# Two scatter rounds of GpSimd moved behind the last step of an attention, with another order of the rounds left over

## What was changed

GpSimd runs no round in steps 29 and 31 (`WITHOUT`). Twenty rounds are left for steps 10 to 31, and twelve come from step 32 on, in steps 32 to 43; the order of these twelve is new. The signal for groups 0 to 5 is still given one round behind round (5, 3), that is `(SOON - 1, 3)`.

```diff
-    FIRST = 2 * GT + 2
-    in_order = [(q, k) for q in range(NG) for k in range(m.K)][:NT - FIRST]
-    rounds = in_order + [(NG - 3, 2), (NG - 2, 0), (NG - 3, 3), (NG - 2, 1), (NG - 1, 0), (NG - 2, 2), (NG - 1, 1),
-                         (NG - 2, 3), (NG - 1, 2), (NG - 1, 3)]
+    FIRST, WITHOUT = 2 * GT + 2, (NT - 3, NT - 1)
+    in_order = [(q, k) for q in range(NG) for k in range(m.K)][:NT - FIRST - len(WITHOUT)]
+    rounds = in_order + [(NG - 3, 0), (NG - 3, 1), (NG - 2, 0), (NG - 3, 2), (NG - 2, 1), (NG - 3, 3), (NG - 2, 2),
+                         (NG - 1, 0), (NG - 2, 3), (NG - 1, 1), (NG - 1, 2), (NG - 1, 3)]
+    round_steps = [r for r in range(FIRST, FIRST + len(rounds) + len(WITHOUT)) if r not in WITHOUT]
...
-            if 0 <= r - FIRST < len(rounds):
-                q, k = rounds[r - FIRST]
-                rt.scatter(pool, it, q, xf[:, q % XF, :, :], k, r - FIRST, gdone,
+            if r in round_steps:
+                turn = round_steps.index(r)
+                q, k = rounds[turn]
+                rt.scatter(pool, it, q, xf[:, q % XF, :, :], k, turn, gdone,
                            (lambda: delta_deviation(it, NT - 1)) if r == NT else None)
...
-        for r in range(FIRST + len(rounds)):
+        for r in range(round_steps[-1] + 1):
...
-            if r - FIRST == rounds.index((SOON - 1, 3)) + 1:
+            if r == round_steps[rounds.index((SOON - 1, 3)) + 1]:
                 rt.wait_landed(pool, range(SOON - 2, SOON))
                 pool.sem_inc(tb.landed, SOON)
```

## What the kernel has to compute

```python
x = x + _L0_xattn_ref(_layernorm(x, axis=-1), ctx_2048, ...)
x = x + _L0_ffn_ref(_layernorm(x, axis=-1), ...)           # 16 experts, 2 per token
x = x + _L1_xattn_ref(_layernorm(x, axis=-1), ctx_2048, mask_BxS2_ik0, ...)
x = x + _L1_ffn_ref(_layernorm(x, axis=-1), ...)           # 32 experts, 4 per token

# _L1_ffn_ref
logits = x @ gate_w.T + gate_b
topk_logits, topk_idx = jax.lax.top_k(logits, K)
topk_weight = jax.nn.softmax(topk_logits.astype(jnp.float32), axis=-1)
...
xt = x[token of each choice, ordered by expert]
gate = ragged_dot(xt, w_gate, group_sizes) + b_gate[gid]
up = ragged_dot(xt, w_up, group_sizes) + b_up[gid]
outs = ragged_dot((clip(up) + 1) * glu(gate), w_down, group_sizes) + b_down[gid]
y = jnp.sum(outs * topk_weight[..., None], axis=1)
```

## Where the time went without the edit

| | before |
|---|---|
| time, median of 3 runs | 1657.18 us (1657.18 to 1659.89) |
| the profiled execution, its own time | 1656.57 us |
| span of its trace | 1654.6 us |
| PE (TensorE) busy | 1516.9 us, 92% |
| DVE (VectorE) busy | 1335.9 us, 81% |
| ACT (ScalarE) busy | 1117.5 us, 68% |
| POOL (GpSimd) busy | 1065.0 us, 64% |
| scatter into `rows_in`, L1199 on POOL, x192 | 191.6 us busy, mean 998 ns |
| chain that ended last, by engine | PE 74%, issue 8%, POOL 7%, DVE 5%, DMA 4% |

### One profiled run, no edit

How to read it: one execution, slowest core, us unless ns; L and a number is a source line. 1 busy time by engine, 2 the same in 40 slices (tenths; PEclk the granted TensorE clock), 3 DMA queues, 4 the chain that set the end, 5 groups by cost and what they waited for, 6 DMA issues and landing times.

```text
span 1654.6 us, 44338 instructions
## 1 busy us (share of the span) xinstructions
PE 1516.9 (92%) x15008; PEld 1233.5 (75%) x15008; DVE 1335.9 (81%) x2913; ACT 1117.5 (68%) x3561; POOL 1065.0 (64%) x1071
## 2 busy tenths in 40 slices
PE   7999999999999999998997997899997489999968
PEld 6888888888888888886665885566665379999956
DVE  5889999989899998988664455688888668888877
ACT  4888888888888888885332674777664157777710
POOL 4666666666666666665565576546777767766630
PEclk9999999999999999999999998999999589999979
DMA  8411011110000000001222664512224466555448
GB/s 236 147 48 48 25 48 48 48 31 15 21 22 19 14 21 21 22 8 50 112 82 85 183 218 159 148 51 68 82 90 173 175 188 206 192 177 171 137 176 336
DMA packets 105324, 169.55 MB, mean 102 GB/s; under 512 B 18943, under 2 KB 78788, under 8 KB 104720
## 3 DMA queue, kind: packets, MB, share of 16 engines
q1 hardware_dynamic: 80016, 108.71, 21.4%
q0 software_dynamic: 20736, 53.83, 8.6%
q10 hardware_dynamic: 4352, 4.20, 0.7%
HBM read 95.31 MB, written 75.76 MB: 103 GB/s over the span
## 4 chain that ended last, share of the span: by engine, by line
PE 74%; issue 8%; POOL 7%; DVE 5%; DMA 4%; SPq 1%; ACT 1%; POOLq 0%; DVEq 0%; ACTq 0%
PE layers_banks L325 15%; PE layers_banks L296 14%; PE layers_banks L885 10%; PE layers_banks L311 9%; PE layers_banks L896 6%; POOL l_rows_in L1199 4%; PE layers_banks L1298 3%; PE layers_banks L279 3%; PE layers_banks L285 3%; PE layers_banks L873 3%; DMA l_rows_in<-layers_arena,l_routing_group_slots 3%; PE layers_banks L1311 2%; PE layers_banks L2355 1%; PE layers_banks L1065 1%; POOL layers_arena L1488 1%
## 5 line engine op out<-in xcount | busy, mean ns | idle before, releaser
L470 POOL TENSOR_TENSOR w_down<-w_down,layers_arena 128x1024 f32<-128x1024 f32 x256 | 483.4, 1893 | 238.2 <-DVE layers_arena L424 237.1
L391 ACT ACTIVATE w_down<-layers_banks,layers_arena 128x256 f32<-128x256 f32 x1024 | 468.6, 499 | 3.1 <-DVE layers_arena L418 3.1
L429 DVE COPY w_down<-layers_banks 128x1024 f32<-128x1024 f32 x256 | 312.2, 1220 | 41.5 <-PE layers_banks L311 37.9
L418 DVE TENSOR_REDUCE layers_arena<-layers_banks 128x4 f32<-128x1024 f32 x256 | 309.5, 1209 | 29.6 <-PE layers_banks L296 29.5
L1000 POOL DMA_INDIRECT l_by_token<-layers_arena x240 | 241.4, 1006 | 113.1 <-issue 78.0
L296 PE MATMUL layers_banks<-layers_arena 64*128 64x256 f32 x2048 | 281.3, 387 | 2.8 <-ACT w_down L391 2.1
L325 PE MATMUL layers_banks<-w_down,layers_arena 128*64 128x256 f32 x2048 | 249.4, 385 | 1.4 <-DVE w_down L429 1.3
L391 ACT ACTIVATION_READ_ACCUMULATOR w_down<-layers_banks,layers_arena 128x1 f32 x1024 | 239.3, 234 | 0.0
L1199 POOL DMA_INDIRECT l_rows_in<-layers_arena,l_routing_group_slots x192 | 191.6, 998 | 57.6 <-issue 43.8
L311 PEld LDWEIGHTS layers_banks<-ident,w_down 64*128 64x128 f32 x4096 | 169.5, 139 | 77.5 <-issue 71.6
L296 PEld LDWEIGHTS layers_banks<-layers_arena 64*128 64x128 f32 x2048 | 211.0, 190 | 5.6 <-issue 2.7
(11 more groups left out here) (256 smaller groups left out, 2601.7 us busy)
## 6 DMA issues: line engine op xcount, KB each, us to landing
layers_arena<-l_rows_in SPq DMA_DIRECT2D x240, 136.0 KB
weights<-l_by_token SPq DMA_DIRECT2D x32, 512.0 KB, 9.5
layers_arena<-in_ctx SPq DMA_DIRECT2D x64, 128.0 KB, 2.9
layers_arena<-l_by_token SPq DMA_DIRECT2D x32, 256.0 KB, 3.0
weights<-in_w_gu SPq DMA_DIRECT2D x16, 512.0 KB
l_rows_in<-zeros SPq DMA_DIRECT2D x12, 544.0 KB
l_rows_in<-zeros SPq DMA_DIRECT2D x1, 4352.0 KB
x_sb<-in_x SPq DMA_DIRECT2D x32, 128.0 KB, 2.6
```

Of the source, the lines that this page charges most:

```text
L391: last = nc.scalar.activation(prob[:, n % 4, c, :], ps_s[:, n % 2, c, :], ACT.Exp, bias=negmax[:, n % 2, c:c + 1], accum_out=sums[:, n % 2 ...
L418: nc.vector.tensor_reduce(negmax[:, n % 2, :], ps_s[:, n % 2, :, :], AX.X, ALU.max, negate=True).then_inc(max_ready, 1)
L429: nc.vector.tensor_copy(prob_t[:, n // 2 % 2, n % 2, :, :, :].rearrange("p k c (d s) -> p d (k c) s", d=2), ps_t[:, :, :, :].rearrange("p ...
L470: nc.gpsimd.tensor_tensor(prob[:, n % 4, :, :], prob[:, n % 4, :, :], rsum[:, n % 2, :].unsqueeze(2).to_broadcast([P, 4, A_N]), ALU.mult). ...
```

## Measured

The edit hardly moved the run time (+0.37%).

| | before | after |
|---|---|---|
| time, median of 7 runs each | 1657.18 us (1656.79 to 1659.89) | 1665.43 us (1658.93 to 1667.61) |
| ratio, 95% interval | | 1.0037 [1.0023, 1.005] |
| the profiled execution, its own time | 1656.57 us | 1658.93 us |
| span of its trace | 1654.6 us | 1656.9 us |

A forecast was written before the change was run, and what follows sets the result against it. GpSimd was taken to set the pace, its landing signal opening the experts: some 2.5 us saved, six rounds of 33 us more, signal about 9 us late, passed through to the end: 1657.2 + 9 = 1666 us, range 1662 to 1669.

The forecast's parts named there:

- what the two steps without a round give: Steps 29 to 32 of the attention: two rounds fewer on GpSimd, some 2.5 us of the path into the last step saved.
- VectorE's three waits for GpSimd: In steps 29 to 32, before: 1.13, 1.91 and 1.27 us; no more than those 4.3 us could come back.
- the signal, and not the tables, opens the experts after the change: Opening of the experts: signal at 1336.5, about 9 us behind 1327.24; the rival, tables alone counting, would give 1654.7 us.
- before the change the tables and the signal came within a microsecond of each other: Opening of the experts, before: last scatter ends at 1326.51, experts' loads begin at 1327.24, just behind the tables.
- the signal leaves when the round in front of it ends: GpSimd behind the last step: signal taken at 1326.51 before, and behind the seventh round, at 1336.5, after.
- The sum: From the deviation's end at 1303.5, six more rounds, 33 us, put the signal at 1336.5, about 9 us late.
- The pace of the rounds: GpSimd's scatter behind the last step: three rounds take 16.5 us, 5.5 us each, with no gap between them.
- the wait of 3.96 us for the weights of group 6: GpSimd, round of step 33: waited 3.96 us before; after the change it need no longer wait.
- the later end of the scatter is covered: GpSimd during the experts: its scatter ends some 5 us later, which the later experts cover.

## Looking back

### Why the prediction was right in direction and mechanism, and where its size was off

**The main cause.** GpSimd sends the rows to the experts in rounds of four indirect DMAs, and gives the signal that opens the experts when the rows of groups 0 to 5 have landed; the last round of these is called (5, 3). The change makes (5, 3) the sixth and not the third round behind the attention's last step, and with that it makes this signal the last condition for opening the experts. Counted from a row of GpSimd that the change cannot touch (one of its powers, "the deviation", in step 25 of the attention), the signal moved from 72.8 to 82.5 us, SyncE's first load of rows from 78.7 to 84.0 us, 5.3 us later, and the end by 4.5 us; in a second trace of the changed kernel the load and the end moved by 5.3 and 4.2 us. The timed loss is 0.37% [0.23, 0.5], 6.1 us.

Further runs show that this is the cause. With nothing changed in the kernel before but the signal given two rounds later, the first load came 5.1 us later, the end 5.4 us later, and the ratio was 1.0024 [1.001, 1.0039]. With the two steps still left without a round, but the order changed so that (5, 3) is the fifth round behind the last step, the first load was back at 79.0 us; the ratio was 1.0019 [1.0003, 1.0035], because a second, smaller loss then appeared at the experts' output buffers. With ten of these buffers in place of eight, the order alone decides: 1.0038 [1.0024, 1.0052] with the order of the change, 1.0003 [0.999, 1.0016] with (5, 3) as the fifth.

**Right: what the two steps without a round give.** The estimate was some 2.5 us of the path into the last step. The block tables were made 2.6 us earlier (76.9 to 74.3 us behind the deviation in step 25). Two of VectorE's three waits for GpSimd vanished; the one of 1.91 us in step 31 stayed, because the round of step 30 was still there.

**Right: the signal, and not the tables, opens the experts after the change.** SyncE's waits show it: before, GpSimd's signal first and then 4.6 us for the tables; after, a single wait, ended by the signal. So the 2.6 us gained bring nothing. Even with both losses undone the kernel only came back to the time before. No order that was run with the two steps left out lets the signal come ahead of the tables, so whether the 2.6 us can be had at all stays open.

**Wrong: that before the change the tables and the signal came within a microsecond of each other.** The prediction took the signal to leave at 1326.51, when the round in front of it ended. It came at about 1327.24 - 4.6 = 1322.6 us, 4.6 us ahead of the tables. These 4.6 us were slack that the change had to use up before it cost anything.

**Wrong: that the signal leaves when the round in front of it ends.** It stands behind that round in the program, but it is not held until the round is done. In the changed kernel the signal came at about 1330.1 us, while the round in front of it, the seventh, ran on to 1333.97. It came 2.5 us behind the start of the last DMA of (5, 3) at 1327.62; before, 2.6 us behind the start of that DMA at 1319.98. So it follows the landing of (5, 3).

**The sum.** The forecast was that the experts open 1336.5 - 1327.24 = 9 us later; they opened 5.3 us later. The pace of the rounds was right: the end of the seventh was forecast 1336.5 - 1249.83 = 86.7 us behind the deviation of step 25 and measured 1333.97 - 1247.65 = 86.3. The signal, too, moved about as far as forecast, 9.7 us against 1336.5 - 1326.51 = 10, since it was put too late by about 4 us in both kernels. What the sum lacks is the slack of 4.6 us. Taken right, (5, 3) comes three rounds of 5.5 us later, 16.5 us, less the wait of 3.96 us for the weights of group 6, which is no longer there, less the 2.6 gained on the way, less the slack of 4.6: 5.3 us, as measured. That the forecast of 1666 us lies so near the median of 1665.43 is in part luck: the loss is 8.25 us by the medians of these seven runs, but 6.1 us by the ratio, and 5.55 by the medians of 11 more runs against 29 of the kernel before.

**Right in this kernel, by a small margin: the later end of the scatter is covered.** The prediction said that GpSimd ends its scatter some 5 us later and that the later experts cover it. The first store of the experts moved by 6.6 us (113.7 to 120.3), and ten output buffers in place of eight gained nothing (1.0038), so it was covered. But only the later opening covered it: with the opening won back, VectorE waited 3.57 us at the ninth pair for a stored buffer, and TensorE was idle for 2.34 us.

### What to carry to other kernels

Work that is moved from a paced loop to behind it pays twice if something opens on it there: look for every signal that is counted from the moved work (here the opening of the experts and the start of their stores), and put the order of the rest so that the round the signal hangs on comes first. Before a later signal is priced, read from the waits of the engine that receives it how long that engine still waits for something else behind the signal: here that was 4.6 us, a slack that was used up first. And undoing one limit shows the next: with the opening won back, the late stores still cost 2.34 us on TensorE, and only both edits together brought the time back.

### What the runs showed of the hardware

A semaphore signal that stands behind four indirect DMAs in GpSimd's program left before they had started. In the kernel before with the signal given two rounds later, SyncE's wait for it ended at 1332.3 us, and the four DMAs of the round in front of the signal started from 1332.51 on, the last two at 1335.06 and 1336.33. The Trainium skill says in "Perfetto Trace Analysis", section "Sequencer Loop", that a sequencer pushes engine instructions into a queue and starts to execute control instructions in its own microcode; the trace agrees, with a signal 0.2 us ahead of the first of these DMAs and 4.0 us ahead of the last.

The landing of a scatter round is not of a fixed length. From the start of the last DMA of (5, 3) to the signal it took 2.6 us before and 2.5 us after, but 3.3 us with (5, 3) as the fifth round (DMA at 1322.91, signal at about 1326.2). Where two rounds of one group came back to back, the second waited 4.17 us in one place and 1.52 us in the next.

A stall of TensorE can cost more than its length. Behind 5.27 us without a matmul the granted clock was 0.50, the lower of its two levels (1.2 and 2.4 GHz), for at least the next 2 us, and the first matmuls took 2.07 us in place of 1.03; behind 2.34 us it stayed at 1.00, and the same matmuls took 1.13 us.

Executions of the kernel before, 29 on one chip, ran from 1651.09 to 1661.45 us. One trace of each kernel compares only from a common row on: by the ends of the spans alone the change would have cost 2.3 us.
